# At most three row scatters under way, over three semaphores, in a routed-expert transformer block

## The chip, the cores and the metric

The kernel runs on one core of one Trainium2 chip. The metric is the device time of one execution in microseconds. One execution was also taken by the profiler; its rows are quoted below, with times from the start of its span.

## The reference, cut to what matters

`x` has shape (2, 1024, 128): 2048 tokens of 128 values. Three blocks follow one another, each with a residual:

```python
x = x + 0.5 * ffn(layernorm(x))
x = x + attention(layernorm(x))
x = x + 0.5 * ffn(layernorm(x))

def ffn(x):                                  # x: 2048 x 128
    shared = (silu(x @ sg) * (x @ su)) @ sd
    logits = x @ gate_w                      # 32 experts
    ids = argmax(logits)                     # one expert for each token
    xs = x * sigmoid(max(logits))[:, None]
    # each token through its own expert's three matrices, 128 -> 256 -> 128
    routed = (silu(xs @ rg[ids]) * (xs @ ru[ids])) @ rd[ids]
    return shared + routed
```

Attention has 16 heads of 8 values over sequences of 1024.

## The kernel before

The tokens lie in 16 tiles of 128. Everything is raw code for each engine, ordered by semaphores; no scheduler moves anything.

**A feed-forward phase**, `ffn(n)` with n = 0 and 1, runs twice, before and after attention. VectorE normalises the rows, TensorE computes the logits, and VectorE works out in `place_quad` (L966 to L982) for every token a slot in a table in HBM, `rows_dram[n]`, in which rows of one expert lie together in pages of 64. Four tiles (a quad) get their slots at a time; each quad increments `slots_ready`. GpSimd (POOL) then writes the tiles into the table, one indirect DMA of 128 rows of 132 floats for each tile (L535 to L542), 16 in a phase. Each waits for `slots_ready` of its quad, and in phase 0 for `rows_weighed` too; all 16 increment one semaphore, `scattered`. A wait stands ahead of the first scatter of a quad only; the others follow at once.

**The readers of the table.** SP waits once for all 16 scatters (L400) and then loads pages: `load(j, r)` (L405) brings 64 rows of turn j's own page and 64 of a second page into one of four buffers `xe`. There are 32 turns. In each, TensorE transposes `xe` (L1354), ScalarE copies the result out (`xeT`, L680), TensorE multiplies by the gate and up matrices of the two experts (L1366, L1368), and after SiLU and the product come the transposes (L1375) and the down matmuls (L1383, L1385). Ahead of the turns TensorE waits for `woff_ready`, for the experts' weights (`experts_loaded`, L1390) and for the shared expert (`shy_added`), and reads expert numbers into registers (`weights_of`, L1356). It transposes the `xe` of turns 0 and 1, in this order, before it starts the first gate-up matmul.

**What else is in the queues in phase 0.** SP issues twelve loads of 1 MB of experts' weights (L392 to L395) from the beginning on; they pass while POOL scatters. In phase 1 the weights are resident. After the 16 scatters of phase 0 POOL clears buffers for attention (`clear_stacks`, L524: memsets L525 and L528), and then stores the turns' results, one indirect DMA a turn (L549), each after the ScalarE copy L690.

Of the kernel before, what the change touches and what calls it, by code (L numbers as in the profile page):

```python
# [15 lines left out]
TILES = 16  # L16
# [10 lines left out]
BLANKS = 4  # L27
BATCH_TILES = TILES // 2
NOWHERE = 4 * TOKENS
EPS = 1e-5  # L30


# [103 lines left out]
def ring_signals(n, j, r):  # L136

    tiles_per_ffn = len(range(r % 4, TURNS, 4))
    return 16 * n * tiles_per_ffn + 4 * (j - r % 4)


def at_least(eng, sem, value):

    if not isinstance(value, int) or value > 0:
        eng.wait_ge(sem, value)


def build(nc, x_in, w_qkv_v, w_qkv_ut, w_o_v, w_o_ut, gate_w, sh_gate, sh_up, sh_down, r_gate, r_up, r_down, out):

    def quad_rows(rows, g):  # L150

        part = rows[g // 2 * BATCH_TILES * P:(g // 2 + 1) * BATCH_TILES * P, :].rearrange("(p t) h -> p t h", t=BATCH_TILES)
        return part[:, 4 * (g % 2):4 * (g % 2) + 4, :]
# [4 lines left out]
    with ExitStack() as ctx:  # L158
        def sb(name, shape, dt=F32):
            return ctx.enter_context(nc.sbuf_tensor(name, shape, dt))  # L160

        def sem(name):
            return ctx.enter_context(nc.semaphore(name))
# [23 lines left out]
        xn = sb("xn", [P, TILES, ROW])  # L187
# [106 lines left out]
        eid_row = sem("eid_row")  # L294
        woff_ready = sem("woff_ready")
        slots_ready = sem("slots_ready")
        scattered = sem("scattered")
        shg_ps = sem("shg_ps")
        shsilu_sb = sem("shsilu_sb")
        shh_sb = sem("shh_sb")  # L300
# [76 lines left out]
        def _(sp):  # L377
# [19 lines left out]

            def ffn(n):

                sp.wait_ge(scattered, 16 * TILES * (n + 1))  # L400

                def clear(j):
                    sp.dma_start(rows_dram[1][bass.ds(j * P, P), :], empty_row[:, :]).then_inc(prefilled[1], 16)

                def load(j, r):  # L405
                    at_least(sp, xeT_ps, n * TURNS + j - 3)
                    at_least(sp, ids_done, n * TURNS + j - 3)
                    sp.dma_start(xe[r][:, :], rows_dram[n].rearrange("(s q) r -> s q r", s=2)[:, bass.ds(j * PAGE, PAGE), :]).then_inc(xe_loaded[r], 16)

                for r in range(4):  # L410
                    load(r, r)
                if n == 0:
                    for r in range(4):
                        clear(r)
                with sp.Fori(1, TURNS // 4) as k:
                    for r in range(4):
                        load(4 * k + r, r)
                        if n == 0:
                            clear(4 * k + r)
                for i in range(4):  # L420
                    sp.wait_ge(y_stored[i], ring_signals(n + 1, i, i))
                for g in range(QUADS):
                    sp.dma_start(y_back[g], quad_rows(y_dram[n], g)).then_inc(y_loaded[g], 16)

            def attention():
# [53 lines left out]
                for u in range(1, UNITS):  # L479
                    load_m(u)  # L480
                    done = (u - 1) // 2
                    if u % 2 and 1 <= done <= STACKS:
                        sp.wait_ge(pv_done, CHUNKS * 2 * done)
                        load_stacks(STACKS + done - 1)

            ffn(0)
            attention()
            ffn(1)
            for g in range(QUADS):
                sp.wait_ge(out_ready, g + 1)  # L490
# [5 lines left out]
        def _(pool):  # L496
            own = Tally(pool_own)
            blanks = blank_rows.rearrange("p (k r) -> p k r", r=ROW)
            nc.gpsimd.memset(blanks[:, :, 0:P], 0.0)
            nc.gpsimd.memset(blanks[:, :, P:ROW].bitcast(I32), NOWHERE).then_inc(consts_ready, 1)  # L500
            nc.gpsimd.memset(empty_row[:, 0:P], 0.0)
            nc.gpsimd.memset(empty_row[:, P:ROW].bitcast(I32), NOWHERE)
            nc.gpsimd.memset(identf[:, :], 0.0)
# [20 lines left out]
            def clear_stacks():  # L524
                pool.wait_ge(pool_own, own.done(nc.gpsimd.memset(v_all[:, :, :], 1.0)))  # L525
                for i in range(STACKS):
                    for top in (HALF // 2, HALF + HALF // 2):
                        w = own.done(nc.gpsimd.memset(k_stack[i][top:top + HALF // 2, :, :].bitcast(I32), TWO_BF16_ONES))  # L528
                        pool.wait_ge(pool_own, w)
                pool.sem_inc(stacks_cleared, 1)  # L530

            def ffn(n):

                pool.wait_ge(prefilled[n], 16 * (1, TURNS)[n])
                for t in range(TILES):  # L535
                    if t % 4 == 0:
                        pool.wait_ge(slots_ready, n * QUADS + t // 4 + 1)
                        if n == 0:
                            pool.wait_ge(rows_weighed, t // 8 + 1)
                    nc.gpsimd.indirect_dma_start(  # L540
                        rows_dram[n], bass.IndirectOffsetOnAxis(slot_i[:, t:t + 1].bitcast(U32), 0),
                        xn[:, t, :], None).then_inc(scattered, 16)  # L542
                if n == 0:
                    clear_stacks()

                def store(j, r):
                    pool.wait_ge(y_done, n * TURNS + j + 1)
                    pool.sem_inc(stores_begun, 1)
                    nc.gpsimd.indirect_dma_start(  # L549
                        y_dram[n], bass.IndirectOffsetOnAxis(slot_token[:, r:r + 1].bitcast(U32), 0),  # L550
                        yb[r % 4][:, :], None, bounds_check=TOKENS - 1, oob_is_err=False).then_inc(y_stored[r % 4], 16)

                with pool.Fori(0, TURNS // 8) as k:
                    for r in range(8):
                        store(8 * k + r, r)

            def attention():
# [48 lines left out]
                for u in range(1, UNITS):  # L606
                    m_parts(u)
                    if u + 1 < UNITS:
                        pool.wait_ge(pv_done, CHUNKS * u)
                        values(u + 1)  # L610

            ffn(0)
            attention()
            ffn(1)


# [192 lines left out]
        def _(dve):  # L809
            own = Tally(dve_own)  # L810

            def after(ins):
                dve.wait_ge(dve_own, own.done(ins))
# [17 lines left out]
            def inverse_std(first, last):  # L831

                tiles = slice(4 * first, 4 * last)
                v, r, h = var[:, tiles], rstd[:, tiles], newton[:, tiles]
                after(nc.vector.tensor_scalar(v, mv[:, tiles, 1], EPS, None, ALU.add))
                after(nc.vector.tensor_scalar(seed[:, tiles], v.bitcast(I32), 1, None, ALU.logical_shift_right))
# [773 lines left out]
```

## Time and profile before

| | us |
|---|---|
| median of 3 runs | 625.09 |
| lowest and highest | 624.16, 625.09 |
| the profiled execution's own time | 624.77 |
| its span | 623.0 |
| PE, DVE, ACT, POOL busy, share of the span | 87%, 74%, 62%, 24% |
| mean granted TensorE clock | 0.938 |

The span is what the profiler shows from the first to the last instruction; the execution's own time is 1.77 us longer. Busy shares are means over phases that have different limits: phase 0 is roughly the span's first 130 us, attention lasts until about 510 us, phase 1 is the rest. A chain of waits names at each step what released the work that ended last. The time of a DMA "to landing" counts from the start of its issuing instruction until its semaphore shows it complete.

### The profile page before, as it was taken

The page shows a single profiled execution, that of the slowest core. Times are in us where ns is not written, and L with a number is a line of the kernel's source. Part 1 is how long each engine was busy: PE and PEld are TensorE (multiplying, and loading weights), DVE is VectorE, ACT ScalarE, POOL GpSimd, SP SyncE. Part 2 cuts the span into 40 slices and gives each one's busy share as a digit, 9 for nine tenths or more (in the row PEclk, how much of TensorE's full clock was granted, in tenths as well). Part 3 has the DMA queues.
Part 4 walks back from the last instruction along what each step waited for, and adds up shares of the span by engine and source line. Part 5 has one row for each costly group of instructions (what it writes and reads, how often), then busy time and mean ns, then how long its engine had stood idle before and what let it go on. Part 6 is the DMA issues. An engine that isn't in the chain of part 4 may idle for free.

```text
span 623.0 us, 13827 instructions
## 1 busy us (share of the span) xinstructions
PE 542.5 (87%) x4594; PEld 211.6 (34%) x4594; DVE 464.0 (74%) x869; ACT 386.1 (62%) x831; POOL 148.1 (24%) x238
## 2 busy tenths in 40 slices
PE   3774999954789999999999999999999989699991
PEld 3551444422231222222222222222224445434440
DVE  5961444466579999999999999999996778444442
ACT  2521344323513899999999999999997763134440
POOL 2275344524500000000000000000000016225552
PEclk9996999987755999999999999999999999989997
DMA  8995233123341000101001010000000001111113
GB/s 268 352 365 182 78 86 87 46 75 103 116 136 51 2 4 1 53 2 34 23 1 53 3 49 7 4 1 2 2 3 2 2 5 49 34 41 55 51 39 145
DMA packets 39280, 40.70 MB, mean 65 GB/s; under 512 B 5193, under 2 KB 33502, under 8 KB 39216
## 3 DMA queue, kind: packets, MB, share of 16 engines
q1 hardware_dynamic: 36144, 35.58, 18.0%
q0 software_dynamic: 3072, 4.28, 2.1%
q8 instruction: 38, 0.62, 0.4%
q14 instruction: 26, 0.21, 0.1%
HBM read 26.85 MB, written 14.88 MB: 67 GB/s over the span
## 4 chain that ended last, share of the span: by engine, by line
PE 69%; DVE 13%; DMA 6%; issue 5%; POOL 3%; ACT 3%; SPq 0%; POOLq 0%; ACTq 0%; DVEq 0%
PE bank L1505 22%; PE pair L1482 19%; PE pair L1366 8%; PE bank L1383 5%; DVE rowmax L1118 4%; DMA xe<-rows 3%; PE pair L1375 3%; POOL rows L540 2%; PE bank L1354 2%; ACT oT L791 1%; PE bank L1494 1%; PE bank L1434 1%; PE bank L1515 1%; PE pair L1202 1%; DMA q_stack<-y 1%
## 5 line engine op out<-in xcount | busy, mean ns | idle before, releaser
L1118 DVE TENSOR_REDUCE rowmax<-pair 128x1 f32<-128x1024 f32 x256 | 294.7, 1218 | 15.5 <-PE pair L1482 15.5
L778 ACT ACTIVATE arena<-bank 128x512 f32<-128x512 f32 x500 | 271.1, 597 | 30.7 <-PE bank L1494 23.6
L1482 PE MATMUL pair<-k_stack,q_stack 48*128 48x512 bf16 x512 | 162.8, 403 | 11.0 <-DVE rowmax L1118 10.0
L1505 PE MATMUL bank<-arena 128*32 128x256 f32 x2048 | 161.3, 393 | 3.0 <-ACT oT L791 0.7
L1494 PE MATMUL bank<-q_stack,k_stack 51*128 51x512 bf16 x500 | 152.2, 387 | 0.4 <-ACT arena L778 0.4
L1064 DVE TENSOR_TENSOR arena<-pair,arena 128x256 f32<-128x256 f32 x64 | 39.6, 619 | 73.3 <-ACT arena L685 66.7
L549 POOL DMA_INDIRECT y<-yb,slot_token x64 | 62.9, 983 | 85.7 <-ACT yb L690 82.0
L1505 PEld LDWEIGHTS bank<-arena 128*32 128x32 f32 x2048 | 43.5, 108 | 98.5 <-issue 63.5
L1366 PE MATMUL pair<-w_exp,xeT 128*64 x128 | 68.9, 620 | 0.4 <-ACT xeT L680 0.4
L1368 PE MATMUL pair<-w_exp,xeT 128*64 128x512 f32 x128 | 68.9, 621 | 0.0
L1482 PEld LDWEIGHTS pair<-k_stack,q_stack 48*128 48x128 bf16 x512 | 28.5, 95 | 117.7 <-DVE rowmax L1118 83.7
L540 POOL DMA_INDIRECT rows<-xn,slot_i x32 | 31.0, 970 | 71.1 <-DVE slot_i L982 62.2
L690 ACT ACTIVATE yb<-bank 128x128 f32<-128x128 f32 x64 | 17.7, 277 | 47.5 <-PE bank L1385 47.5
L685 ACT ACTIVATE arena<-pair 128x256 f32<-128x256 f32 x64 | 24.5, 383 | 31.4 <-PE pair L1368 31.2
L1383 PE MATMUL bank<-w_exp,arena 128*64 x256 | 41.6, 285 | 0.3 <-DVE arena L1057 0.3
L1385 PE MATMUL bank<-w_exp,arena 128*64 128x128 f32 x256 | 41.7, 285 | 0.0
L567 POOL COPY arena<-v_all 128x288 f32<-128x288 f32 x16 | 8.1, 508 | 128.8 <-PE bank L1505 128.8
L576 POOL TENSOR_TENSOR mpart<-zeros,rowmax 128x16 bf16<-128x16 f32 x16 | 3.5, 222 | 146.1 <-DVE rowmax L1118 146.1
L1494 PEld LDWEIGHTS bank<-q_stack,k_stack 51*128 51x128 bf16 x500 | 30.2, 94 | 11.7 <-ACT arena L778 5.5
L1202 PE MATMUL pair<-identf,xn 128*128 128x128 f32 x48 | 9.9, 360 | 27.1 <-DVE xn L846 20.7
L680 ACT ACTIVATE xeT<-bank 128x128 f32<-128x128 f32 x64 | 17.4, 273 | 20.4 <-PE bank L1354 19.9
L1375 PEld LDWEIGHTS pair<-identf,arena 128*128 128x128 f32 x128 | 12.9, 142 | 49.4 <-DVE arena L1064 39.8
(197 smaller groups left out, 589.3 us busy)
## 6 DMA issues: line engine op xcount, KB each, us to landing
xe<-rows SPq DMA_DIRECT2D x64, 66.0 KB
w_exp<-in_r_gate SPq DMA_DIRECT2D x4, 1024.0 KB, 12.7
w_exp<-in_r_up SPq DMA_DIRECT2D x4, 1024.0 KB, 13.5
w_exp<-in_r_down SPq DMA_DIRECT2D x4, 1024.0 KB, 13.2
rows<-q_stack SPq DMA_DIRECT2D x1, 2112.0 KB, 8.6
rows<-empty_row SPq DMA_DIRECT2D x32, 66.0 KB
q_stack<-y SPq DMA_DIRECT2D x8, 256.0 KB, 3.5
q_parts<-arena SPq DMA_DIRECT2D x12, 128.0 KB, 2.1
```

What stands on the lines that cost most here:

```text
L540: nc.gpsimd.indirect_dma_start(rows_dram[n], bass.IndirectOffsetOnAxis(slot_i[:, t:t + 1].bitcast(U32), 0), xn[:, t, :], None).then_inc(sc ...
L549: nc.gpsimd.indirect_dma_start(y_dram[n], bass.IndirectOffsetOnAxis(slot_token[:, r:r + 1].bitcast(U32), 0), yb[r % 4][:, :], None, bounds ...
L778: nc.scalar.activation(prob[c % 2 * GH + head_of(u, c, k)], ring_bank("score", STEPS * u + i), ACT.Exp, scale=SCALE).then_inc(prob_ready, 1)
L1064: nc.vector.tensor_tensor(h_sb[r % 2].rearrange("p (c i) -> p i c", c=2), by_pair(bank[r % 2][:, INNER:2 * INNER]), by_pair(silu_sb[r % 2] ...
L1118: nc.vector.tensor_reduce(rowmax[u % 2][:, m:m + 1], pair[j % 2][:, :], AX_X, ALU.max).then_inc(smax_read, 1)
L1366: nc.tensor.matmul(bank[r % 2][0:PAGE, :], xeT[r % 2][:, 0:PAGE], w_exp[:, bass.ds(e, 2 * INNER)], start=True, stop=True)
L1368: nc.tensor.matmul(bank[r % 2][PAGE:P, :], xeT[r % 2][:, PAGE:P], w_exp[:, j * WROW:j * WROW + 2 * INNER], start=True, stop=True).then_inc ...
L1383: nc.tensor.matmul(bank[(4, 7)[r % 2]][0:PAGE, 0:P], hT_sb[r % 2][:, c * P:c * P + PAGE], w_exp[:, bass.ds(e + at, P)], start=(c == 0), st ...
L1385: ins = nc.tensor.matmul(bank[(4, 7)[r % 2]][PAGE:P, 0:P], hT_sb[r % 2][:, c * P + PAGE:(c + 1) * P], w_exp[:, j * WROW + at:j * WROW + at ...
L1482: ins = nc.tensor.matmul(pair[j % 2][:, part * BANK:(part + 1) * BANK], q_stack[r][rows, half, l, t * P:(t + 1) * P], k_stack[r][rows, l, ...
L1494: nc.tensor.matmul(ring_bank("score", i), k_stack[r][rows, l, c * P:(c + 1) * P], q_stack[r][rows, half, l, :], start=True, stop=True).the ...
L1505: ins = nc.tensor.matmul(bank[6][32 * h:32 * (h + 1), cols], v_grp[u % 2][:, c, h, :], prob[c % 2 * GH + h][:, cols], start=(c == 0 and w ...
```

## The change

There are now three semaphores, and scatter number k, counted over both phases, increments number k mod 3. Ahead of scatter k, POOL waits until the semaphore that scatter k will use shows all its earlier users landed; the latest of these is scatter k - 3. So not more than three are under way. SP waits for the final counts of all three before it loads pages.

```diff
+IN_FLIGHT = 3
...
-        scattered = sem("scattered")
+        scattered = [sem(f"scattered{i}") for i in range(IN_FLIGHT)]
...
             def ffn(n):
 
-                sp.wait_ge(scattered, 16 * TILES * (n + 1))
+                for i in range(IN_FLIGHT):
+                    sp.wait_ge(scattered[i], 16 * len(range(i, TILES * (n + 1), IN_FLIGHT)))
...
                         if n == 0:
                             pool.wait_ge(rows_weighed, t // 8 + 1)
+                    use, ring = divmod(n * TILES + t, IN_FLIGHT)
+                    if use:
+                        pool.wait_ge(scattered[ring], 16 * use)
                     nc.gpsimd.indirect_dma_start(
                         rows_dram[n], bass.IndirectOffsetOnAxis(slot_i[:, t:t + 1].bitcast(U32), 0),
-                        xn[:, t, :], None).then_inc(scattered, 16)
+                        xn[:, t, :], None).then_inc(scattered[ring], 16)
```

## Rows read from the trace of the kernel before

**Rows 1.** The page: the chain that ended last, by engine and line.
```profile
PE 69%; DVE 13%; DMA 6%; issue 5%; POOL 3%; ACT 3%; SPq 0%; POOLq 0%; ACTq 0%; DVEq 0%
```

**Rows 2.** The chain in time order, 43 to 70 us: start, duration, what.
```profile
45.14 5.55 DMA rows<-xn,slot_i
50.70 0.02 issue
50.72 0.69 SPq L408
51.41 0.05 issue
51.45 4.62 DMA xe<-rows
56.08 0.04 issue
56.12 0.48 PE bank L1354
56.59 1.04 PE pair L1366
...
67.36 5.31 DMA xe<-rows
```

**Rows 3.** Timeline of phase 0: start, duration, engine, line [idle before <-releaser].
```profile
24.80 0.16 DVE L982 TENSOR_TENSOR slot_i<-slot_f,first_slot 128x4 int32<-128x4 f32 x1
25.89 1.15 POOL L540 DMA_INDIRECT rows<-xn,slot_i  x1 [21.92 <-DVE slot_i L982]
27.35 0.96 POOL L540 DMA_INDIRECT rows<-xn,slot_i  x1 [0.30 <-issue]
28.61 0.96 POOL L540 DMA_INDIRECT rows<-xn,slot_i  x1 [0.30 <-issue]
...
31.14 0.97 POOL L540 DMA_INDIRECT rows<-xn,slot_i  x1 [0.30 <-issue]
...
45.14 0.96 POOL L540 DMA_INDIRECT rows<-xn,slot_i  x1 [0.31 <-issue]
46.10 2.03 POOL L525 MEMSET v_all<- 128x2304 f32 x1
48.19 7.96 POOL L528 MEMSET k_stack<- 32x1024 int32 x8
66.07 1.00 POOL L549 DMA_INDIRECT y<-yb,slot_token  x1 [9.92 <-ACT yb L690]
```

**Rows 4.** Line L540, landing times: all of phase 0; the first; the third; the last.
```profile
DMA to landing us min/median/max: 5.6/5.8/6.6
...
DMA to landing us min/median/max: 6.1/6.1/6.1
...
DMA to landing us min/median/max: 6.6/6.6/6.6
...
DMA to landing us min/median/max: 5.6/5.6/5.6
```

**Rows 5.** Windows: us, busy of PE, PEld, DVE, ACT, POOL, granted clock, DMA share, GB/s.
```profile
25.00:43.00 18.00, 15.12 (x75) 8.83 (x75) 15.19 (x51) 7.40 (x16) 13.14 (x14) 1.00 1.09 359
43.00:55.00 12.00, 3.18 (x27) 2.83 (x25) 1.76 (x4) 0.00 (x0) 10.99 (x11) 0.82 0.89 295
51.00:52.00 1.00, 0.00 (x0) 0.00 (x0) 0.00 (x0) 0.00 (x0) 0.94 (x2) 0.50 1.10 348
52.50:53.00 0.50, 0.00 (x0) 0.00 (x0) 0.00 (x0) 0.00 (x0) 0.50 (x1) 0.50 0.30 95
55.00:61.00 6.00, 5.33 (x12) 1.32 (x12) 0.61 (x2) 1.36 (x5) 1.09 (x2) 0.51 0.32 89
61.00:65.00 4.00, 4.00 (x25) 1.68 (x26) 2.44 (x8) 1.58 (x6) 0.00 (x0) 1.00 0.23 64
```

**Rows 6.** The last of the twelve loads of weights: its issue, its landing; TensorE's first transpose.
```profile
41.12 3.27 SPq L395 DMA_DIRECT2D w_exp<-in_r_down  x1
...
w_exp<-in_r_down SPq DMA_DIRECT2D x1, 1024.0 KB, 13.1
...
55.11 0.45 PE L1354 MATMUL bank<-identf,xe 128*128 128x128 f32 x1 [8.06 <-DMA xe<-rows]
```

**Rows 7.** Line L540, landing times of the 16 scatters of phase 1.
```profile
DMA to landing us min/median/max: 2.3/2.3/3.4
```

**Rows 8.** Timeline of phase 1.
```profile
525.55 0.96 POOL L540 DMA_INDIRECT rows<-xn,slot_i  x1 [0.30 <-issue]
...
530.64 0.16 DVE L982 TENSOR_TENSOR slot_i<-slot_f,first_slot 128x4 int32<-128x4 f32 x1
531.08 0.95 POOL L540 DMA_INDIRECT rows<-xn,slot_i  x1 [4.57 <-DVE slot_i L982]
...
534.86 0.96 POOL L540 DMA_INDIRECT rows<-xn,slot_i  x1 [0.30 <-issue]
537.16 22.88 SPq L408 DMA_DIRECT2D xe<-rows  x12
```

**Rows 9.** The chain in phase 1.
```profile
542.72 0.70 DVE xres L891
543.42 0.89 issue
544.31 0.31 PE bank L1354
...
551.91 4.15 DMA xe<-rows
```

## The prediction

> **What bounds the kernel now.** I read the page's chain first: TensorE holds 69% of it, DMA 6%, POOL 3% [rows 1]. The change touches only the scatters, so the question is where they lie in that chain. Cut by time, the chain shows it. In phase 0 it runs through the back-to-back scatters, then through the last one's flight, then SP's issue of the page loads, the load of turn 1's page, the transpose L1354 and the first gate-up matmul [rows 2]. Phase 0's scatters are therefore on the path. In phase 1 the chain goes through VectorE's L891 into TensorE instead [rows 9], and the scatters are beside it.
>
> The timeline gives the beat: a scatter every 1.265 us, 0.96 of work and 0.30 of issue, from 25.89 to 45.14 [rows 3]. The landings differ by phase. In phase 0 a scatter lands 5.6 to 6.6 us after its start [rows 4], while the DMA engines are full (share 1.09, 359 GB/s) with the experts' weights [rows 5]. In phase 1 the median is 2.3 us and the worst is 3.4 [rows 7]. Divided by the beat, that is 5.8 / 1.265 = 4.6 scatters under way in phase 0, and 1.8 in phase 1. A limit of three has to bind in the first and not in the second. The point at which it begins to bind is a flight of 3 x 1.265 = 3.80 us less POOL's reaction.
>
> **What the change removes:** nothing. The same 32 scatters of the same bytes are issued.
>
> **Added waits that are already satisfied** I take at zero. The scatters that open a quad carry waits that were met long before, and still follow after 0.30 us like the others: the one at 31.14 opens a quad with two waits, the one at 28.61 has none [rows 3]. SP's two further waits come to nothing by the same token; were each a tenth of a microsecond, that would be 0.2 us once, inside the range.
>
> **Phase 1: nothing.** Flight 2.3 plus reaction 0.28 is 2.6 us against the 3.80 that three beats already take; even the worst flight, 3.4, gives 3.7. What hides an error here: the first twelve scatters have 4.57 us of idle POOL behind them, since the last quad's slots come only at 530.80 [rows 8]. The last four must land for SP at 537.16. Turn 1's page is then in after at most the 5.36 us that the same step took in phase 0 (50.72 to 56.08) [rows 2], at 542.5, and TensorE can use it only at 544.31, after L891 and the register reads [rows 9]. So 1.8 us of delay would be free. Without that cover each microsecond of delay would be paid in full.
>
> **Phase 0: the sum.** I need the flight under the limit, and POOL's reaction to a landing.
>
> *The flight.* Does it stay near 5.8 with only three under way? The rows say yes: the first scatter, with none before it, took 6.1, the third, with two before it, 6.6, and the last, with four before it, 5.6 [rows 4]. The delay is other traffic, not the scatters' own backlog. I take the median, 5.8; the ends are 5.6 and 6.6. The last one's 5.6 is also the one that nothing after it can blur, since it completes the shared semaphore; it speaks against true flights longer than those shown. The Trainium skill ("DMA: Bandwidth & Descriptors", Why a DMA increments its semaphore by 16 and not by 1) says that where DMAs in flight share a semaphore, a count can be filled by a later one's early engines. By that rule the shown flights of the others could be up to about a beat too short, and three separate semaphores would wait for the true ones: four steps of some 7 us in place of 5.8, and a sum near +8; that the last row is the shortest does not bear it out.
>
> *The reaction.* The slots of the last quad are ready at 530.64 + 0.16 = 530.80 and POOL starts at 531.08: 0.28 us [rows 8]. The other example is the first scatter, 24.96 to 25.89: 0.93 us [rows 3], but that one follows 22 us of idleness. I take 0.28, as the wait of a scatter in a burst of scatters, and keep 0.93 as the upper end.
>
> *The steps.* Each semaphore carries a chain of its own, and the slowest one begins with the third scatter, start 28.61 [rows 3], landing 6.6 later at 35.2 [rows 4]. The sixth starts at 35.49 and lands at 41.29, the ninth at 41.57 and 47.37, the twelfth at 47.65 and 53.45. The weights' traffic ends between 52.0 and 52.5 in the kernel before (share 1.10 at 51 to 52, 0.30 from 52.5) [rows 5], a bit earlier if some scatters come later; so from here on a flight is phase 1's 2.3 [rows 7]. The fifteenth starts at 53.73. The sixteenth waits for the thirteenth, which started about 50.2 and must be in by about 54, and for POOL's beat: 53.73 + 1.27 = 55.00. It lands at 57.3. Before, the last landing was at 50.70 [rows 2]. That is **+6.6 us**.
>
> *After the landing.* Turn 1's page came 5.36 us after SP's start. The load that took 4.62 us there overlapped the end of the weights; a later one in a calm stretch took 4.15 [rows 2, 9]. So 0.47 comes back: **-0.5 us**, which could be 0 (another calm one took 5.31 [rows 2]) or 1.
>
> *What was waiting beside it.* The last weights landed at 41.12 + 13.1 = 54.2, and register reads of 0.89 as in phase 1 lead to the first transpose at 55.11 [rows 6, 9]. The weights were thus nearly as late as the pages. After the change the pages are 6 us later and the weights are not; no part of the delay is hidden, and none of the weights' time is gained.
>
> *TensorE's clock.* The granted clock stands at 0.50 (1.2 GHz) at 51 to 52, after TensorE had run out of work, and over 55 to 61 its mean is 0.51, though it works 5.33 of those 6 us; at 61 to 65 it is 1.00 (2.4 GHz) [rows 5]. This slow restart is already paid and moves along with the pages. It could grow only if a longer pause made it longer; no row shows a deeper level. Zero.
>
> *POOL behind the scatters.* The memsets now begin at about 56.0 in place of 46.10 and last 10.1 us, to 66.1. The first store started at 66.07 after 9.92 us of idling [rows 3] and moves 6 us with the turns, to 72. Still 6 us of cover; were it gone, the stores would hold back the `yb` buffers. The memsets now lie beside the first turns instead of in the pause; with TensorE the bound there I take nothing.
>
> Sum: +6.6 - 0.5 = **+6.1 us**. Against the profiled execution's own 624.77 (0.32 below the median of the runs) that gives 630.9. Nothing later ties the turns to a fixed time, so the shift should reach the end whole.
>
> **Rivals.**
>
> *Not slower: the flight shrinks under the limit.* If the 5.8 us were the scatters queueing behind each other, three under way would fly as in phase 1. The limit decides from 3.80 - 0.28 = 3.52 us on; below it no wait is ever real. Then the last scatter still starts at 45.14 and lands at 47.4 instead of 50.7; turn 1's page is in at 52.8, but the weights hold the first transpose at 55.1. With both pages there, two transposes of 0.4 lead to a first matmul at about 55.9 instead of 56.59: -0.7 us, 624.1, which is inside what counts as no change. To be faster by more, the weights would have to land more than half a microsecond sooner too. The Trainium skill's fit for this kind of DMA ("DMA: Bandwidth & Descriptors", Anatomy of one DMA), about 2 us plus the bytes over 436 GB/s, gives an estimate of 2.2 us for 67.6 KB, by which the limit would cost nothing; phase 1 agrees with its 2.3, phase 0 with 5.6 at best does not. For: phase 1's flights. Against: the first scatter, alone, took 6.1.
>
> *Slower than forecast: reaction 0.93 in every step.* The same chain gives the sixth at 36.1, the ninth at 42.9, the twelfth at 49.6. That lands between 53.0, by phase 1's worst flight, and 55.4, so the fifteenth starts between 53.9 and 56.3, the sixteenth a beat later, and lands at 59.9 at worst: +9.2, less 0.5, is +8.7 or 633.5. For: 25.89. Against: the idle POOL before it, and 531.08.
>
> *Smaller:* flights of 5.6 throughout and a quick end. From 28.61 the twelfth then starts at 46.25 and lands at 51.85, the fifteenth at 52.13, the sixteenth at 53.4 and lands at 55.7: +5.0. With the half microsecond off, that is 629.3. If fewer scatters in the traffic brought a flight down to 5.0, the first chain (25.89 and five steps of 5.28) would set the last start, 52.3, and landing, 54.6: +3.9, less 0.5, or 628.2.
>
> That the change doesn't do what it says needs a limit that never binds; with 4.6 under way before, this is the first rival again.
>
> **How the numbers follow.** Forecast, from its small version at 628.2 to 632: 0.72. Reaction or flights at the upper end, 632 and above: 0.15. No waiting: 0.13, of which 0.10 is no change and 0.03 faster. The range leaves out the first rival and the top of the second: 627.8 to 634.0. A measurement of this kernel can tell about 0.2%, 1.25 us, from no change; so slower has 0.87, same 0.10, faster 0.03.
>
> **What would show it.** In the profile after: the fourth scatter of phase 0 starts near 32.2, not 29.9, released by a landing, and the gaps stay so up to a sixteenth start near 55; flights remain at 5.6 to 6.6 until the weights are in at about 54, then fall to 2.3; the first gate-up matmul is near 62.7; phase 1's scatters keep their 1.265 us beat; the clock's slow stretch stays as long. Flights near 3.5 with a beat of 1.3 would make it wrong on the small side. Gaps of 0.9 after each landing, or a first store released by POOL's memsets, would make it wrong on the large side.

## The result and the profile after

The changed kernel takes 631.27 us (median of 9 runs, 629.49 to 632.34) against 624.37 us (10 runs) of the kernel before. The medians differ by 6.9 us. The ratio of the means is 1.0118, 95% interval 1.0099 to 1.0137: about 7.4 us slower, from 6.2 to 8.6. The profiled execution took 631.09 us, span 629.3, against 624.77 and 623.0.

GpSimd's timeline in phase 0 (start, duration, engine, line, what, idle time before and its releaser) answers to [rows 3]:

```profile
28.61 0.96 POOL L545 DMA_INDIRECT rows<-xn,slot_i  x1 [0.30 <-issue]
32.12 0.96 POOL L545 DMA_INDIRECT rows<-xn,slot_i  x1 [2.56 <-DMA rows<-xn,slot_i]
34.36 0.96 POOL L545 DMA_INDIRECT rows<-xn,slot_i  x1 [1.28 <-DVE slot_i L987]
35.67 1.03 POOL L545 DMA_INDIRECT rows<-xn,slot_i  x1 [0.35 <-DMA rows<-xn,slot_i]
...
51.05 0.96 POOL L545 DMA_INDIRECT rows<-xn,slot_i  x1 [1.27 <-DMA rows<-xn,slot_i]
...
55.56 0.96 POOL L545 DMA_INDIRECT rows<-xn,slot_i  x1 [0.30 <-issue]
56.52 2.04 POOL L527 MEMSET v_all<- 128x2304 f32 x1
58.61 7.96 POOL L530 MEMSET k_stack<- 32x1024 int32 x8
73.25 1.00 POOL L554 DMA_INDIRECT y<-yb,slot_token  x1 [6.68 <-ACT yb L695]
```

From the fourth scatter to the fourteenth, POOL stands idle until a landing releases it; the last two follow at the beat again. The last starts at 55.56 instead of 45.14. (At 34.36 the view names VectorE's L987 as the releaser; one of the experiments below shows that it was a landing.) The first three are where they were. The memsets are covered: 6.68 us of idling remain before the first store.

Line L545's landing times: of the sixteen of phase 0, of the twelfth (start 48.82), of the thirteenth (51.05), of the last, and of phase 1:

```profile
DMA to landing us min/median/max: 2.3/5.8/6.8
...
DMA to landing us min/median/max: 5.0/5.0/5.0
...
DMA to landing us min/median/max: 3.0/3.0/3.0
...
DMA to landing us min/median/max: 2.3/2.3/2.3
...
DMA to landing us min/median/max: 2.3/2.3/3.6
```

The flights keep the length of [rows 4] while the weights pass and fall to that of [rows 7] afterwards. The chain in time order answers to [rows 2]:

```profile
40.66 6.20 DMA rows<-xn,slot_i
46.85 0.27 issue
47.12 5.65 DMA rows<-xn,slot_i
52.77 0.27 issue
53.03 0.96 POOL rows L545
...
55.56 2.28 DMA rows<-xn,slot_i
57.86 0.69 SPq L410
...
58.60 4.58 DMA xe<-rows
63.17 0.04 issue
63.22 0.48 PE bank L1359
63.70 1.05 PE pair L1371
```

Where back-to-back scatters stood, flights now follow one another with 0.27 us between. The last landing is at 57.84 against 50.70, +7.14 us, and the first gate-up matmul at 63.70 against 56.59, +7.11.

The clock, by windows with the columns of [rows 5]:

```profile
50.00:51.00 1.00, 0.00 (x0) 0.00 (x0) 0.00 (x0) 0.00 (x0) 0.00 (x0) 0.50 1.10 354
52.00:53.00 1.00, 0.00 (x0) 0.00 (x0) 0.00 (x0) 0.00 (x0) 0.01 (x1) 0.50 0.32 108
62.00:66.00 4.00, 2.78 (x8) 0.72 (x9) 0.00 (x0) 0.83 (x3) 3.77 (x5) 0.50 0.36 100
67.00:70.00 3.00, 2.81 (x14) 0.87 (x12) 1.48 (x5) 1.21 (x4) 0.00 (x0) 1.00 0.21 59
```

TensorE, which ran out of work at 46.8, is at 1.2 GHz (0.50) by 50 and stays there until after 66 us; from 67 on it is at 2.4. The restart has moved, but it is also shorter. From the first gate-up matmul to the rise of the clock (which falls inside the windows 60.5 to 61, mean 0.57, before, and 66.5 to 67, mean 0.75, after) it is some 4.4 us before and 3.1 after. The weights' traffic ends by 52, before the last scatters start.

Read off the timelines, in us:

| moment | before | after | shift |
|---|---|---|---|
| SP issues the first page load, phase 0 | 50.72 | 57.86 | +7.14 |
| POOL's first store | 66.07 | 73.25 | +7.18 |
| POOL's last store, phase 0 | 126.28 | 132.02 | +5.74 |
| first scatter of phase 1 | 511.59 | 517.45 | +5.86 |
| SP issues the first page load, phase 1 | 537.16 | 543.06 | +5.90 |
| last store of phase 1 | 612.28 | 618.61 | +6.33 |

The delay is complete when phase 0's pages are loaded. In these two executions the turns of phase 0 then give back 1.4 us, which is taken up again where the prediction is gone through. Phase 1's scatters add 0.04 us.

### The profile page after: what moved, and what is told of

Its sections match the earlier page's. It is cut to its first block, busy times and chain, and to the rows that moved or that the text cites. A ratio compares the mean times of both kernels' runs of the same rounds, so it can differ in the third digit from the quotient of the medians.

```text
span 629.3 us, 13832 instructions
## 1 busy us (share of the span) xinstructions
PE 540.6 (86%) x4594; PEld 210.9 (34%) x4594; DVE 463.6 (74%) x869; ACT 386.0 (61%) x831; POOL 148.1 (24%) x238
## 4 chain that ended last, share of the span: by engine, by line
PE 68%; DVE 14%; DMA 9%; issue 4%; ACT 3%; POOL 1%; SPq 0%; POOLq 0%; ACTq 0%; DVEq 0%
PE bank L1510 22%; PE pair L1487 18%; PE pair L1371 7%; PE bank L1388 5%; DVE rowmax L1123 4%; DMA xe<-rows 3%; DMA rows<-xn,slot_i 3%; PE pair L1380 3%; ACT oT L796 1%; PE bank L1499 1%; PE bank L1359 1%; PE bank L1520 1%; PE pair L1207 1%; PE bank L1439 1%; DMA q_stack<-y 1%
## 5 line engine op out<-in xcount | busy, mean ns | idle before, releaser
L1510 PEld LDWEIGHTS bank<-arena 128*32 128x32 f32 x2048 | 43.5, 108 | 98.5 <-issue 63.5
L1371 PE MATMUL pair<-w_exp,xeT 128*64 x128 | 68.4, 617 | 0.4 <-ACT xeT L685 0.4
L1373 PE MATMUL pair<-w_exp,xeT 128*64 128x512 f32 x128 | 68.4, 617 | 0.0
L545 POOL DMA_INDIRECT rows<-xn,slot_i x32 | 31.0, 968 | 81.6 <-issue 41.3
L695 ACT ACTIVATE yb<-bank 128x128 f32<-128x128 f32 x64 | 17.7, 277 | 46.8 <-PE bank L1390 46.8
L1359 PE MATMUL bank<-identf,xe 128*128 128x128 f32 x64 | 19.1, 301 | 18.6 <-DMA xe<-rows 16.9
```

The source lines that it names most:

```text
L545: nc.gpsimd.indirect_dma_start(rows_dram[n], bass.IndirectOffsetOnAxis(slot_i[:, t:t + 1].bitcast(U32), 0), xn[:, t, :], None).then_inc(sc ...
L1371: nc.tensor.matmul(bank[r % 2][0:PAGE, :], xeT[r % 2][:, 0:PAGE], w_exp[:, bass.ds(e, 2 * INNER)], start=True, stop=True)
L1373: nc.tensor.matmul(bank[r % 2][PAGE:P, :], xeT[r % 2][:, PAGE:P], w_exp[:, j * WROW:j * WROW + 2 * INNER], start=True, stop=True).then_inc ...
L1510: ins = nc.tensor.matmul(bank[6][32 * h:32 * (h + 1), cols], v_grp[u % 2][:, c, h, :], prob[c % 2 * GH + h][:, cols], start=(c == 0 and w ...
```

## The experiments

Ratios are to runs of the kernel before on the same chip, with 95% intervals.

**Which wait costs.** Two kernels keep the three semaphores and drop the wait between scatters in one phase:

```diff
-                    if use:
+                    if use and n == 0:      # e1_first_phase_only
+                    if use and n == 1:      # e2_second_phase_only
```

> Theory A (the whole cost is the wait for landings in phase 0): as the changed kernel, +6 to +7 us over before (ratio about 1.010 to 1.012), last landing of phase 0 near 57.8 us. Theory B (the waits of phase 1, though met, cost issue time): clearly less than the changed kernel, by more than 1 us.

> Theory A: no change, within 1 us of before, phase 1's scatters keep their beat of 1.265 us. Theory B: slower by more than 1 us.

Measured: 1.0101 (1.0079 to 1.0124) with the waits of phase 0 alone, 0.9993 (0.9979 to 1.0008) with those of phase 1 alone. The page loads begin at 57.64 in the first (expected near 57.8) and 50.70 in the second. Theory A holds; B falls by the second kernel: the waits of phase 1 can cost 0.5 us at most. The first alone would not settle it, as its ratio and the changed kernel's differ by 1.1 us and their intervals overlap.

**Whether the semaphores themselves cost.** All waits between scatters out, three semaphores and SP's three waits kept:

```diff
-                    if use:
-                        pool.wait_ge(scattered[ring], 16 * use)
```

> Three semaphores without any wait between scatters. Theory A: no change, last landing of phase 0 at 50.7 us as before. Rival C (the three semaphores and SP's three waits cost by themselves): slower by 1 us or more. If the shared semaphore had blurred the shown flights, they would now read longer than 5.6 to 6.6 us, up to 7; if not, the same.

Measured: 0.9998 (0.9981 to 1.0016); C, at 1 us or more, falls. The flights of phase 0 in this kernel:

```profile
DMA to landing us min/median/max: 5.8/6.0/7.3
```

That is 0.2 us more in the median than with the shared semaphore [rows 4], and the last landing came at 51.0 in place of 50.7. The Trainium skill ("DMA: Bandwidth & Descriptors", Why a DMA increments its semaphore by 16 and not by 1) says that a shared count can be filled by a later DMA's early engines. The trace allows an effect of that kind of 0.2 us in the median, not of a beat; one execution doesn't show that it is this. SP's first page load started 0.35 us later there (51.07).

**How the cost goes with the limit.** The number alone is changed, to 4, 2 and 1:

```diff
-IN_FLIGHT = 3
+IN_FLIGHT = 4      # e4_four; 2 in e8_two, 1 in e7_one
```

> Limit of four. Theory A (flights stay near 5.9 us whatever the limit): a chain of four steps of 6.2 to 6.7 us; the last start near 49.8, last landing near 52.9, so +2.2 us over before, and +1.5 to +2.5 at the end. Rival D (scatters queue behind each other, flights shrink with the limit): flights of 6 at four and 4.5 at two; no such proportion of the cost to the number.

> Limit of two. Theory A: eight scatters started by 46.3 us, last start near 61.2, last landing near 63.5, so +12.8 us. Rival D: +6 to +8.

> Limit of one: each scatter flies alone. Theory A: flights of about 6 us while the weights load (until about 51 us), 2.3 after; five scatters by 51 us, then eleven at about 2.6 to 3.1 us each; last landing near 82.7, so +32 us. Rival D: the lone flights are 2.3 from the start, a step is 2.6 to 3.1, last landing near 70, +20.

| limit | first page load, phase 0 | its shift | the same, phase 1, shift | ratio |
|---|---|---|---|---|
| none | 50.72 | | | |
| 4 | 55.00 | +4.3 | +5.2 | 1.0048 (1.0030 to 1.0067) |
| 3 | 57.86 | +7.1 | +5.9 | 1.0118 (1.0099 to 1.0137) |
| 2 | 64.36 | +13.6 | +14.3 | 1.0222 (1.0204 to 1.0239) |
| 1 | 83.78 | +33.1 | +51.1 | 1.0778 (1.0753 to 1.0802) |

In phase 0 the limits of two and one come out as A said, within 1.1 us (63.5 and 82.7 expected). Four missed: a last landing at 54.96 for an expected 52.9, and some 3 us at the end for 1.5 to 2.5. Half of the miss is the last start, 50.76 instead of 49.8. The chain there runs through the scatters that open a quad, at 25.88, 32.87, 39.81 and 46.98, with 0.8 us between a landing and the next start; the experiment on the order of waits, below, bears on these. The other half is the end: the last four scatters took 5.7, 5.6, 5.2 and 4.2 us. I had let the last drop to 3.1 with the end of the weights, which comes too early for scatters started before 51. Limit one also showed what I had left out of its sum. In phase 1 a scatter alone takes 2.3 and starts its successor after that, so its sixteen run from 545.07 to 585.93, 40.9 us in place of 23.3. The 4.57 us of idle POOL that cover phase 1 are used up, and 18 us more are paid.

Scatters that fly alone are the direct test of rival D. GpSimd's timeline with limit one, and the landing times of the four scatters started before 46 us:

```profile
25.90 1.15 POOL L545 DMA_INDIRECT rows<-xn,slot_i  x1 [21.91 <-DVE slot_i L987]
32.25 0.96 POOL L545 DMA_INDIRECT rows<-xn,slot_i  x1 [5.19 <-DMA rows<-xn,slot_i]
...
52.08 0.96 POOL L545 DMA_INDIRECT rows<-xn,slot_i  x1 [5.58 <-DMA rows<-xn,slot_i]
54.65 0.96 POOL L545 DMA_INDIRECT rows<-xn,slot_i  x1 [1.61 <-DMA rows<-xn,slot_i]
...
DMA to landing us min/median/max: 5.7/6.2/6.4
```

With no other scatter anywhere, a flight still takes about 6 us, and from 52 on, with the weights in, 2.3. Their own queue is not the cause; D falls.

**Whether it is the weights.** Their twelve loads are moved behind phase 0's scatters and the first four page loads, without and with the limit:

```diff
-            for e in range(0, EXPERTS, step):
-                ...
                 for r in range(4):
                     load(r, r)
                 if n == 0:
+                    load_weights()
                     for r in range(4):
                         clear(r)
```

> The twelve loads of weights are issued only after the scatters of phase 0 landed; no limit. Theory A (the weights' traffic makes the flight long): flights of phase 0 fall to 2.3 us; last landing near 45.14 + 2.3 = 47.4. The kernel is much slower (some 30 us or more), since the weights come late. Rival D (own backlog): flights stay near 5.8.

> The same with the limit of three. Theory A: the limit costs nothing here, the same beat of 1.265 us and the same time as e5_late_weights_no_limit within 1.5 us. Rival D: again 6 to 7 us slower than it.

Measured: 1.0579 (1.0558 to 1.0601) and 1.0591 (1.0568 to 1.0613), medians 662.49 and 662.97. With the limit, GpSimd's timeline and the landing times of phase 0:

```profile
28.62 0.96 POOL L547 DMA_INDIRECT rows<-xn,slot_i  x1 [0.31 <-issue]
29.89 0.96 POOL L547 DMA_INDIRECT rows<-xn,slot_i  x1 [0.30 <-DMA rows<-xn,slot_i]
...
45.19 0.96 POOL L547 DMA_INDIRECT rows<-xn,slot_i  x1 [0.31 <-issue]
...
DMA to landing us min/median/max: 2.3/2.3/3.7
```

The same limit now costs nothing: a gap grows to 0.43 once, and the last start moves from 45.14 to 45.19. The two medians are 0.5 us apart, within the 1.5 expected. The weights' traffic is what makes the flight long, and the limit expensive. Where it holds the scatters up, in the DMA engines or at the memory, no run here shows.

**Which instruction carries the wait.** In the changed kernel the scatters that open a quad began later after their landing than the others: 27.35 + 6.2 = 33.55 to 34.36, or 0.8 us, against 0.25. Ahead of them the trace has a semaphore instruction of its own, at 33.6:

```profile
L544 POOLq EVENT_SEMAPHORE  x1: 43/43/43, 33.6 to 33.6; - x1
```

The experiment turns the order of the waits round:

```diff
+                    use, ring = divmod(n * TILES + t, IN_FLIGHT)
+                    if use:
+                        pool.wait_ge(scattered[ring], 16 * use)
                     if t % 4 == 0:
                         pool.wait_ge(slots_ready, n * QUADS + t // 4 + 1)
                         if n == 0:
                             pool.wait_ge(rows_weighed, t // 8 + 1)
-                    use, ring = divmod(n * TILES + t, IN_FLIGHT)
-                    if use:
-                        pool.wait_ge(scattered[ring], 16 * use)
```

> As the changed kernel, but POOL waits for the landing before it waits for slots_ready and rows_weighed, at the scatters that open a quad. In the changed kernel these scatters start 0.76 to 0.81 us after the landing, the others 0.25. Theory E (the landing's wait, coming last, sits in an instruction of its own ahead of the scatter, and the scatter's preparation begins only after it): with the order turned round, either order can put the late wait on the scatter itself; if it does, the reaction is 0.25 everywhere and the last landing comes 0.5 us sooner, near 57.3. Rival: the number of waits sets it, the reaction stays at 0.76 and the landing at 57.8. The time of the whole moves by 0.5 us at most.

GpSimd's timeline, the fifth, ninth and thirteenth scatter, and the last:

```profile
33.53 0.95 POOL L545 DMA_INDIRECT rows<-xn,slot_i  x1 [0.38 <-DMA rows<-xn,slot_i]
...
41.70 0.96 POOL L545 DMA_INDIRECT rows<-xn,slot_i  x1 [0.74 <-DMA rows<-xn,slot_i]
...
50.76 0.96 POOL L545 DMA_INDIRECT rows<-xn,slot_i  x1 [1.94 <-DMA rows<-xn,slot_i]
...
55.03 0.95 POOL L545 DMA_INDIRECT rows<-xn,slot_i  x1 [0.30 <-issue]
```

Their landings were at 33.24, 41.43 and 50.44, so the reactions are now 0.29, 0.27 and 0.32. The fifth scatter starts 0.8 us sooner than in the changed kernel. Its slots had been ready since 26.3 in that kernel, so it was the landing that held it there, and not L987. The instruction of its own is again the last wait in the code, now that for `rows_weighed`, and it was met long before. The first page load comes at 57.32, 0.54 sooner, as expected. Theory E holds. The ratio, 1.0091 (1.0073 to 1.0109), lies below that of the changed kernel, but the intervals meet; the 0.54 us are shown by the trace and not by the time of the whole.

**Page loads in two halves**, on the kernel before and on the changed one:

```diff
-                    sp.dma_start(xe[r][:, :], rows_dram[n].rearrange("(s q) r -> s q r", s=2)[:, bass.ds(j * PAGE, PAGE), :]).then_inc(xe_loaded[r], 16)
+                    for s in range(2):
+                        sp.dma_start(xe[r][s * PAGE:(s + 1) * PAGE, :], rows_dram[n][s * (SLOTS // 2):(s + 1) * (SLOTS // 2), :][bass.ds(j * PAGE, PAGE), :]).then_inc(xe_loaded[r], 16)
```

VectorE and TensorE, which wait for a page, then wait for twice the count.

> The kernel before, with each page load cut into two DMAs of 64 rows. If the 4.6 us of a page load come from its outer dimension of two, which puts it on two of the 16 DMA engines, each half lands in 2 to 3 us and phase 0's first gate-up matmul starts 0.5 to 1 us sooner, phase 1's no sooner, and the stalls on pages in the turns shrink: 1 to 3 us faster. Rival: SP's double issue (0.55 us for each half) takes it back: no change or slower.

> The same on the changed kernel, where the weights no longer hold the first transpose: from the last landing to the first gate-up matmul 4.5 us in place of 5.8, so a gain of 1 to 4 us on the changed kernel, and still slower than e10_split_pages by about 7 us.

Measured: 1.0129 (1.0109 to 1.0150) and 1.0262 (1.0243 to 1.0280), so both slower. For the first the rival was right, and more than right. The second was expected to gain 1 to 4 us on the changed kernel and lost about 9. In the changed kernel the start did shorten, from first page load to first gate-up matmul 57.67 to 62.09, 4.4 us instead of 5.8. But SP's queue can't keep the pace, as its timeline (without the limit) shows:

```profile
50.71 5.03 SPq L409 DMA_DIRECT2D xe<-rows  x8
...
65.06 1.23 SPq L409 DMA_DIRECT2D xe<-rows  x2
66.49 0.42 SPq L403 DMA_DIRECT2D rows<-empty_row  x1
```

In phase 0 two half loads and a clear come round every 2.25 us in the mean (2.6 in the lines above), where one load and a clear came every 2.0, and the stores span 67.4 us instead of 60.2. Over 60 to 126 us SP's page loads and clears are 49% of the chain that ended last; before, it holds none of them. In phase 1, without clears, the stores span 57.5 instead of 58.3.

**A version that beats both.** [Rows 9] show 0.89 us of issue between L891 and the first transpose of phase 1: TensorE's register reads, which stand behind its waits. They need `woff_ready` alone, and are moved up in the kernel before:

```diff
                 pe.wait_ge(woff_ready, n + 1)
+                e = weights_of(0, 8)
                 pe.wait_ge(experts_loaded, 16 * 12)
                 pe.wait_ge(shy_added, 4 * n + SH_AHEAD[n])
...
-                e = weights_of(0, 8)
                 x_transpose(0, 0)
```

> The kernel before, with TensorE's register reads of expert numbers moved ahead of its waits for the weights and the shared expert. If phase 0's first transpose stood at the weights' landing (54.2 us) plus 0.89 of reads, it now stands at 54.2 to 54.4 in place of 55.1, while the first gate-up matmul stays at 56.5, since it needs turn 1's page. In phase 1 the 0.89 us after L891 goes from the path: first gate-up matmul 0.8 us sooner after the last page-load issue, and the whole 0.5 to 1 us faster than before, about 0.1%. Rival: the reads run ahead anyway, nothing moves.

Measured: 0.9973 (0.9961 to 0.9984), 1.7 us faster, more than expected. In phase 0 the first transpose stands at 55.13 and did not come sooner, since in this execution page 0 itself came at 55.02 (before, at 54.42). In phase 1 the distance from the first page load to the first gate-up matmul fell from 7.95 to 7.14. The clock changed too; windows 544 to 546 and 546 to 550 of this kernel, then of the kernel before:

```profile
544.00:546.00 2.00, 0.88 (x4) 0.47 (x6) 0.71 (x2) 0.45 (x2) 0.00 (x0) 1.00 0.15 41
546.00:550.00 4.00, 4.00 (x19) 1.18 (x17) 1.59 (x5) 1.76 (x6) 0.00 (x0) 1.00 0.13 30
```

```profile
544.00:546.00 2.00, 1.32 (x6) 0.47 (x6) 0.00 (x0) 0.45 (x2) 0.00 (x0) 0.91 0.12 29
546.00:550.00 4.00, 4.00 (x12) 0.86 (x10) 1.22 (x4) 1.25 (x4) 0.00 (x0) 0.62 0.09 20
```

Before, TensorE had stood still for 1.6 us ahead of the first transpose, and its clock dropped after the work resumed; here, with 0.8 us of stillness, it stayed at 2.4 GHz, and 19 matmuls fit where 12 did. But the stillness alone doesn't decide. The execution with a limit of two stood still as long as the kernel before:

```profile
557.91 0.47 PE L1359 MATMUL bank<-identf,xe 128*128 128x128 f32 x2 [1.64 <-DVE xres L896]
```

Its granted clock stayed at 1.00 from 556 to 568. The changed kernel with half loads behaved the same way after 1.63 us. In the ten other executions with this pause the clock dropped. So one execution doesn't show that the early reads kept the clock up. Nor does it show where the 1.7 us come from: from the first page load of phase 1 to its last store it took 74.9 us, the kernel before 75.1, and the executions without this edit and with whole page loads spread from 74.3 to 76.5, but for the limit of one.

## Why the prediction was right, point by point

- **Where the scatters lie.** Phase 0 on the path, phase 1 beside it: shown by the two single-phase kernels.
- **The flight stays near 5.8 under the limit.** Shown at limits 4, 3, 2 and 1, and tied to the weights by moving them. The first rival (a flight that shrinks) is thereby out. By the Trainium skill's fit for such a DMA ("DMA: Bandwidth & Descriptors", Anatomy of one DMA), about 2 us plus bytes over 436 GB/s, an estimate of 2.2 us, the limit would be free: the trace agrees where the weights are away, 2.3 us, and not where they pass, 5.8.
- **Met waits and three semaphores cost nothing.** Shown within what the runs can tell, about 1 us: 0.9993 and 0.9998.
- **The sum up to the last landing: +6.6, measured +7.14.** The mis-sized term is the reaction, 0.28 for every scatter. It is right for those whose wait sits on the scatter itself, and 0.8 for the openers of a quad; turning the waits round took back 0.54, and the last landing then came at 57.30, where the sum had it. Part of this agreement is luck. The chain that ended last went through scatters 2, 5, 8, 11 and 14, with flights of 6.03, 6.20 and 5.65 in the last three steps, and not through 3, 6, 9, 12 and 15 with 5.8 throughout. On the forecast's own chain the first flights took 6.8, 5.9 and 6.2 us and the last, scatter 12's, only 5.0, as the weights were ending. The second rival, 0.93 at every step, had nearly the right size for three of the thirteen scatters with a wait and the wrong reason: it was not POOL's idleness.
- **Half a microsecond back on turn 1's page: a miss.** From SP's first issue to the page's arrival it took 5.31 us (57.86 to 63.17), against 5.36. The load itself took 4.58 us instead of 4.62, so the end of the weights had not slowed it.
- **The weights' landing no longer matters, and the memsets' cover moves along.** As forecast; the page loads, 7.14 us later, set the first transpose.
- **The slow clock moves along unchanged: a miss in this execution.** It moved, but after the first gate-up matmul it lasted 3.1 us and not 4.4. At half the pace 1.3 us less are worth some 0.65 us, an estimate from these two numbers. The kernel with the waits of phase 0 alone shows 4.4 again, so it is not the limit as such.
- **The shift reaches the end whole.** Not in the profiled pair: of 7.1 us, 5.9 arrive in phase 1 and 6.3 at the end. From the first gate-up matmul to the last store of phase 0, which no kernel here changes but those with half loads, before took 69.8 us, after 68.4, the kernel with the waits turned round 68.6, and the nine others 69.8 to 70.8. After and the turned waits are also the two with the shortest slow clock, 3.1 and 3.3 us, where the others had 3.6 to 6.3. That this makes up part of the difference is not shown. That the 1.4 us would vanish in a mean is what the ratio suggests (7.4 us, 6.2 to 8.6), but no run isolates it.

The forecast of +6.1 thus fell short by about one microsecond at the first gate-up matmul (+7.11): half of it the openers' reaction, half the page's half microsecond. That the profiled execution came out at 631.09, against a forecast of 630.9, is luck: what its later turns gave back made up for most of the two misses.

## What to carry to other kernels

In these runs a limit on DMAs in flight was free where flight plus reaction was below the number times the issue beat (phase 1 with three: 2.6 against 3.8 us) and cost time where it wasn't (phase 1 with one: 2.6 against 1.27). Take the flight from the stretch in question, since the bulk loads beside it made it two and a half times as long here. When several waits stand ahead of a GpSimd DMA, try the one that is met last first in the code, which took off 0.5 us here, and look in the trace which one got an instruction of its own. Look for register reads behind a wait that they don't need.

## What the hardware showed that I had not expected

- A wait in an instruction of its own ahead of an indirect DMA costs 0.5 us more after its release (0.8) than one carried by the DMA (0.27).
- Each page load costs SP 0.5 to 0.6 us of issue. Doubling their number made SP the bound of phase 0, 7 us lost, although each transfer on the chain became shorter (3.2 and 3.45 us against 4.6 and 5.3).
- A stillness of TensorE of 1.6 us was followed by a drop of the granted clock in ten executions (before, to 0.62 in the mean over 546 to 550 us) and by none in two, at the same place. One of 0.8 us, in one execution, was not followed by a drop.
